# First scores, table loads and the order of chunks in a graph attention kernel on eight cores

## The diff under test

The own rows' normalisation becomes exp(-1/2 ln) on ScalarE, the square root of the bound a power on GpSimd, and one table set serves all of ScalarE's functions. The own scores of both kinds come from one product for each tile; the first scores are scaled as columns and turned into rows, in place of turned roots, copies and a product. VectorE forms the first gates. Each chunk's moments form a batch of their own, GpSimd makes half of chunk 1's h, the x loads go behind other units, and the adjacency band is laid out unit by unit in memory. The last stretch by groups takes four tiles instead of eight.

```diff
-OWN_BY_DVE = 6
+OWN_BY_DVE = 4
...
-BATCHES = [(1, 2), (2, 3), (3, 5), (5, 7), (7, 8)]
+BATCHES = [(n, n + 1) for n in range(1, 8)]
 GROUPS = [(0, 3), (3, 5), (5, 7), (7, 8)]
-WARM_FIRST, WARM_BEFORE, WARM_TURNED, WARM_BEHIND = 14, 4, 3, 4
+WARM_FIRST, WARM_BEFORE, WARM_TURNED, WARM_SCORES, WARM_BEHIND = 10, 7, 3, 1, 3
...
-            X_BEHIND = {1: 2, 3: 3, 5: 4, 6: 5, 9: 6, 12: 7}
+            X_BEHIND = {2: 2, 5: 3, 9: 4, 13: 5, 17: 6, 21: 7}
...
-                nc.gpsimd.tensor_scalar(squares[:, :], squares[:, :], 2.0 ** 100, 2.0 ** -100, ALU.min, ALU.max)\
-                    .then_inc(squares_ready, 1)
-                pool.wait_ge(bound_ready, 1)
+                link(nc.gpsimd.tensor_scalar(squares[:, :], squares[:, :], 2.0 ** 100, 2.0 ** -100, ALU.min, ALU.max))
+                link(nc.gpsimd.tensor_tensor(bound[:, :], squares[:, :], plus_half[:, :], ALU.pow))
...
+            def normalise_last_half_of_first():
+                tiles = range(TILES + HALF, 2 * TILES)
+                to = h[:, 1, HALF:TILES, :]
+                for j in tiles:
+                    ins = nc.gpsimd.tensor_scalar(h[:, 1, j - TILES, :], xs[:, j, :], scale[:, j:j + 1], shift[:, j:j + 1],
+                                                  ALU.mult, ALU.add)
+                link(ins)
+                link(nc.gpsimd.tensor_scalar(to, to, 0.0, None, ALU.max))
...
             bounds_and_flag()
-            gate_first()
+            moments(0)
             pool.wait_ge(own_h, OWN_BY_DVE)
             pool.wait_ge(own_h_last, TILES - OWN_BY_DVE)
             pool.wait_ge(own_scale, 1)
             pool.wait_ge(d_ready, 1)
             own_sources((0, FIRST_SOURCES)).then_inc(first_sources, 1)
-            moments(0)
-            pool.wait_ge(d_ready, 2)
             own_sources((FIRST_SOURCES, HALF)).then_inc(sources_ready, 1)
             scale_and_shift(0)
+            pool.wait_ge(d_ready, 2)
             own_sources((HALF, TILES)).then_inc(sources_ready, 1)
+            normalise_last_half_of_first()
+            multiply_by_a2(1, (HALF, TILES))
+            multiply_by_a2(1, (0, HALF))
             moments(1)
-            multiply_by_a2(1, (0, HALF))
-            multiply_by_a2(1, (HALF, TILES))
+            scale_sources(1)
             scale_and_shift(1)
-            scale_sources(1)
             add_to_sum(0)
             add_to_sum(1)
-            moments(2)
-            multiply_by_a2(2, (0, TILES))
-            scale_and_shift(2)
-            add_to_sum(2)
-            scale_sources(2)
-            multiply_by_a2(3, (0, TILES))
-            moments(3)
-            scale_and_shift(3)
-            add_to_sum(3)
-            scale_sources(3)
-            nc.gpsimd.tensor_scalar(x_less_one[:, :, :], xs[:, 0:TILES, :], -1.0, None, ALU.add).then_inc(x_less_ready, 1)
-            multiply_by_a2(4, (0, TILES))
-            moments(4)
-            scale_and_shift(4)
-            add_to_sum(4)
-            scale_sources(4)
-            for n in range(5, CHUNKS):
+            for n in range(2, CHUNKS):
                 multiply_by_a2(n, (0, TILES))
-                add_to_sum(n)
-                scale_sources(n)
+                if n + 1 < CHUNKS:
+                    moments(n)
+                    scale_and_shift(n)
+                if n == 2:
+                    scale_sources(n)
+                    add_to_sum(n)
+                else:
+                    add_to_sum(n)
+                    scale_sources(n)
+                if n == 3:
+                    nc.gpsimd.tensor_scalar(x_less_one[:, :, :], xs[:, 0:TILES, :], -1.0, None, ALU.add)\
+                        .then_inc(x_less_ready, 1)
             fold_sum()
             mean_in_pieces()
...
-            nc.scalar.activation(table_loads[:, 0:1], ones[:, 0:1], ACT.Sqrt)
+            nc.scalar.preload_act_table_set("natural_log_exp_and_others")
             act.wait_ge(w_a_done, 1)
             nc.scalar.copy(w_a[:, :], w_a_ps).then_inc(w_a_ready, 1)
-            nc.scalar.activation(spent[:, :], w_a_ps[:, 0:F], ACT.Square, accum_out=squares[:, :]).then_inc(squares_done, 1)
-            act.wait_ge(squares_ready, 1)
-            nc.scalar.activation(bound[:, :], squares[:, :], ACT.Sqrt, scale=float(F)).then_inc(bound_ready, 1)
-            act.wait_ge(var_ready, 1)
-            nc.scalar.activation(scale[:, 0:TILES], var[:, :], ACT.Sqrt, scale=1.0 / F).then_inc(std_ready, 1)
+            nc.scalar.activation(spent[:, :], w_a_ps[:, 0:F], ACT.Square, scale=float(F) ** 0.5, accum_out=squares[:, :])\
+                .then_inc(squares_done, 1)
+            act.wait_ge(own_mean_ready, 1)
             for t in range(OWN_BY_DVE, TILES):
                 nc.scalar.activation(h[:, 0, t, :], xs[:, t, :], ACT.Relu, bias=own_minus_mean[:, t:t + 1])\
                     .then_inc(own_h_last, 1)
-            nc.scalar.activation(table_loads[:, 1:2], ones[:, 0:1], ACT.Exp)
-            for half in range(2):
-                act.wait_ge(root_turned, half + 1)
-                nc.scalar.copy(half_of(root_rows, half), root_rows_ps[:, half, :]).then_inc(root_rows_ready, 1)
+            act.wait_ge(var_ready, 1)
+            nc.scalar.activation(ln_var[:, :], var[:, :], ACT.Ln, scale=1.0 / F).then_inc(std_ready, 1)
+            act.wait_ge(std_ready, 1)
+            nc.scalar.activation(scale[:, 0:TILES], ln_var[:, :], ACT.Exp, scale=-0.5).then_inc(own_scale, 1)
+            act.wait_ge(own_turn_done, 2)
+            nc.scalar.copy(half_of(own_turned, 1), own_turned_ps[:, 1, :]).then_inc(own_last_turned, 1)
             act.wait_ge(lift_ready, 1)
-            act.wait_ge(own_s2, 1)
-            d_and_beta((0, FIRST_SOURCES))
+            act.wait_ge(own_scores_ready, 1)
+            d_and_beta((0, HALF))
...
+                def form_gate(u, s):
+                    act.wait_ge(raw_in[u], 16)
+                    nc.scalar.activation(gate[:, u, s, :], raw[:, u, s, :], ACT.Sign).then_inc(gate_ready, 1)
+
                 for half in range(2):
-                    act.wait_ge(z_ready, half + 1)
-                    nc.scalar.activation(half_of(rbc, half), half_of(z_rows, half), ACT.Exp, bias=beta_bias[:, 0:1],
+                    act.wait_ge(s1_rows_done, half + 1)
+                    nc.scalar.activation(half_of(rbc, half), half_of(rbc, half), ACT.Exp, bias=beta_bias[:, 0:1],
                                          scale=SLOPE - 1.0).then_inc(r_ready, 1)
-                act.wait_ge(raw_in[0], 16)
-                nc.scalar.activation(gate[:, 0, 1, :], raw[:, 0, 1, :], ACT.Sign).then_inc(gate_ready, 1)
-                act.wait_ge(own_s2, 3)
-                d_and_beta((FIRST_SOURCES, TILES))
-                form_gates(1)
+                form_gate(0, 1)
+                form_gate(1, 0)
+                form_gate(1, 1)
+                act.wait_ge(own_scores_ready, 2)
+                d_and_beta((HALF, TILES))
                 form_gates(2)
                 normalise(1, 0)
                 form_gates(3)
-                normalise(1, 1)
+                form_gates(4)
                 source_factors(1)
-                for n in range(1, CHUNKS):
+                form_gates(5)
+                form_gates(6)
+                normalise(2, 0)
+                form_gates(7)
+                normalise(2, 1)
+                form_gates(8)
+                source_factors(2)
+                form_gates(9)
+                normalise(3, 0)
+                form_gates(10)
+                normalise(3, 1)
+                form_gates(11)
+                form_gates(12)
+                source_factors(3)
+                normalise(4, 0)
+                form_gates(13)
+                normalise(4, 1)
+                form_gates(14)
+                form_gates(15)
+                source_factors(4)
+                normalise(5, 0)
+                for n in range(4, CHUNKS):
...
+            link(nc.vector.tensor_tensor(total[:, :], even[:, :, 1], odd[:, :, 1], ALU.add))
+            nc.vector.tensor_scalar(own_minus_mean[:, :], total[:, :], -0.5, None, ALU.mult).then_inc(own_mean_ready, 1)
             nc.vector.tensor_tensor(dif[:, :], even[:, :, 1], odd[:, :, 1], ALU.subtract)
             nc.vector.tensor_tensor(var[:, :], even[:, :, 2], odd[:, :, 2], ALU.add)
-            link(nc.vector.tensor_tensor(total[:, :], even[:, :, 1], odd[:, :, 1], ALU.add))
-            nc.vector.scalar_tensor_tensor(dif[:, :], dif[:, :], F / 4, dif[:, :], ALU.mult, ALU.mult)
-            link(nc.vector.tensor_scalar(own_minus_mean[:, :], total[:, :], -0.5, None, ALU.mult))
-            nc.vector.scalar_tensor_tensor(var[:, :], var[:, :], F * LN_EPS, dif[:, :], ALU.add, ALU.add)\
-                .then_inc(var_ready, 1)
-
+            dve.wait_ge(own_mean_ready, 1)
             for t in range(OWN_BY_DVE):
-                nc.vector.tensor_scalar(h[:, 0, t, :], xs[:, t, :], own_minus_mean[:, t:t + 1], 0.0, ALU.add, ALU.max)\
-                    .then_inc(own_h, 1)
-            dve.wait_ge(std_ready, 1)
```

(116 more changed lines are left out.)

## The computation

```python
h = jnp.maximum(_layernorm(x, axis=-1), 0.0)       # x: 8192 x 128, eps 1e-5
Wh = h @ W                                         # W: 128 x 128
s1, s2 = Wh @ a[:128, 0], Wh @ a[128:, 0]
e = leaky_relu(s1[:, None] + s2[None, :], 0.2)
masked = where(adj > 0, e, -9e15)                  # adj: 8192 x 8192, int32
out = x + elu(softmax(masked, axis=1) @ Wh)
```

## Baseline

| | |
|---|---|
| time, median of 3 runs | 149.07 us (148.46 to 149.76) |
| the profiled execution: time, span of its slowest core | 149.08 us, 147.3 us |
| spans of the eight cores | 145.5 to 147.3 us |
| busy: TensorE, VectorE, ScalarE, GpSimd | 133.5, 109.7, 93.8, 87.7 us |
| DMA | 38.63 MB, 325 to 360 GB/s in most slices from 15 to 115 us |
| TensorE waits ahead of L841 | 8.3 us |
| h of four tiles on ScalarE (L436) | 1.64 us |
| 25 source tiles in a row (400 multiply records, in the chain that ended last from 75.10) | 44.91 us, 1.80 us each |
| power of 8 or 16 columns on GpSimd (L323) | 1.67, 2.93 us |
| one addition to the sum of h (L351) | 2.37 us |

### Its profile

One profiled execution on the slowest core, in us unless ns is written; L12 is line 12 of the kernel. 1 busy time (PEld: TensorE's weight loads), 2 busy tenths in 40 slices (PEclk: granted clock), 3 DMA queues, 4 the chain that ended last, 5 costly groups with the idle time before them and its releaser, 6 DMA issues.

```text
span 147.3 us, 2863 instructions; the slowest of 8 cores (145.5 to 147.3 us)
## 1 busy us (share of the span) xinstructions
PE 133.5 (91%) x1119; PEld 128.5 (87%) x1119; DVE 109.7 (74%) x173; ACT 93.8 (64%) x130; POOL 87.7 (60%) x121
## 2 busy tenths in 40 slices
PE   4995987767994999999999999999999999999991
PEld 3783987757994999999999999999999999999980
DVE  0958797479938999979597798699779999310453
ACT  4287536859807992998099949949995990002221
POOL 3167867199799863999989962475096807400000
PEclk9999999999999699999999999999999999999998
DMA  5899999999999999999999999999999900000111
GB/s 164 175 277 326 358 318 355 325 349 319 360 325 343 345 333 327 350 343 340 296 298 311 332 345 336 340 338 338 340 334 347 323 22 4 7 0 0 53 40 53
DMA packets 6930, 38.63 MB, mean 262 GB/s; under 512 B 768, under 2 KB 1536, under 8 KB 2944
## 3 DMA queue, kind: packets, MB, share of 16 engines
q1 hardware_dynamic: 6768, 38.34, 79.1%
q10 hardware_dynamic: 144, 0.07, 0.2%
HBM read 37.88 MB, written 0.52 MB: 261 GB/s over the span
## 4 chain that ended last, share of the span: by engine, by line
PE 46%; POOL 14%; DMA 12%; ACT 8%; DVE 8%; issue 5%; SPq 4%; POOLq 0%; DVEq 0%; ACTq 0%
PE ps L841 44%; DMA raw<-adj_t 12%; ACT gate L480 5%; POOL products L332 4%; DVE weights L636 3%; ACT h L436 3%; DVE stats L559 3%; POOL scale L323 2%; POOL x_less_one L408 2%; POOL hsum L351 2%; SPq L192 2%; POOL sources L341 1%; DVE s L566 1%; PE ps L871 1%; PE ps L862 1%
## 5 line engine op out<-in xcount | busy, mean ns | idle before, releaser
L841 PE MATMUL ps<-sources,weights 128*128 128x129 f32 x1024 | 119.5, 278 | 8.3 <-DVE weights L636 6.2
L841 PEld LDWEIGHTS ps<-sources,weights 128*128 128x128 f32 x1024 | 117.3, 194 | 10.0 <-DVE weights L636 4.9
L636 DVE SCALAR_TENSOR_TENSOR weights<-ps,beta,gate 128x1024 f32<-128x1024 f32 x63 | 78.3, 1277 | 10.2 <-ACT gate L480 9.5
L480 ACT ACTIVATE gate<-raw 128x2048 uint8<-128x2048 int32 x31 | 57.9, 1896 | 5.2 <-DMA raw<-adj_t 5.2
L332 POOL TENSOR_TENSOR products<-h,w_a 128x1024 f32<-128x1024 f32 (+1 forms) x8 | 16.7, 2092 | 13.9 <-ACT h L436 13.8
L436 ACT ACTIVATE h<-xs,shift,scale 128x128 f32<-128x128 f32 x56 | 23.0, 480 | 0.0
L341 POOL TENSOR_TENSOR sources<-h,sources 128x512 f32<-128x512 f32 x14 | 14.4, 1048 | 4.5 <-ACT beta L443 4.3
L351 POOL TENSOR_TENSOR hsum<-hsum,h 128x1024 f32<-128x1024 f32 x7 | 16.6, 2366 | 0.1
L441 ACT ACTIVATE sources<-s,d_bias,d_scale 128x8 f32<-128x8 f32 (+2 forms) x9 | 3.6, 401 | 19.7 <-DVE s L566 19.7
L566 DVE TENSOR_REDUCE s<-products 128x8 f32<-128x1024 f32 (+1 forms) x8 | 8.6, 1081 | 6.1 <-POOL products L332 6.1
L559 DVE BATCH_NORM_STATS2 stats<-xs 128x6 f32<-128x128 f32 x60 | 13.2, 278 | 0.0
(11 more groups left out here) (88 smaller groups left out, 70.5 us busy)
## 6 DMA issues: line engine op xcount, KB each, us to landing
raw<-adj_t SPq DMA_DIRECT2D x31, 1024.0 KB, 12.2
xs<-x SPq DMA_DIRECT2D x7, 512.0 KB, 16.3
raw<-adj_t SPq DMA_DIRECT2D x2, 512.0 KB, 9.2
xs<-x SPq DMA_DIRECT2D x2, 256.0 KB, 3.0
out<-late SPq DMA_DIRECT2D x2, 128.0 KB, 1.7
out<-late SPq DMA_DIRECT2D x1, 192.0 KB, 1.9
wta<-w_ta ACTq DMA_DIRECT2D x1, 65.0 KB, 3.1
wf<-w SPq DMA_DIRECT2D x1, 64.0 KB, 12.7
```

Source lines behind the costliest of these rows:

```text
L480: nc.scalar.activation(gate[:, u % GATE_SLOTS, :, :], raw[:, u % RAW_SLOTS, :, :], ACT.Sign)\
L636: nc.vector.scalar_tensor_tensor(weights[:, j % WT_SLOTS, :], rbc, beta[:, j:j + 1], gate[:, u % GATE_SLOTS, s, :], ALU.max, ALU.mult)\
L841: return nc.tensor.matmul(acc[g][:, t - first, :], weights[:, j % WT_SLOTS, t * P:(t + 1) * P], sources[:, j, :], start=j == 0 and t == fi ...
```

## Forecast, written ahead of the run

TensorE was taken to bound the kernel, gains coming only from the start or gaps up to 46.14. The sum was 149.07 - 1.6 - 1.0 + 0.4 = 146.9; predicted 146.7 us, range 143.8 to 149.2.

## Measured

New time over old: 1.0273, so slower.

The changed kernel took 153.28 us (152.59 to 153.79, four runs) where the kernel before took 149.22 us (148.46 to 149.76). The ratio is 1.0273, with a 95% interval of 1.0210 to 1.0336. The forecast was 146.7 us.

The account below looks back on a forecast made before the run.

Parts of the forecast that it names:

- The start brings nothing: Start of TensorE's work at 15.09: perhaps 1 us sooner, not kept, as gates of tiles 6 and 7 wait until 25.39.
- Tile 13 at 44.5 us: Chain to weights 13: from 39.7, products 2.35, chunk 2's reduction 1.22 and weights 1.28 reach 44.5 us.
- The term for gates 6: ScalarE's step between chunk 2's power and shift, reaching 34.0, and half of h: gates 6 last until 34.5.
- Another transfer late: Strongest way to end slower: gates 3 or 4 arrive 3 us late, about 150.3 us; slower by over 1%: chance 0.11.
- A gain of 1.6 us over 46.14: TensorE at tile 13: resumes at 44.5 where before it resumed at 46.14 after a wait of 1.98; 1.6 us gained.
- The clock gives 1 us back: Granted clock of 0.94 from 30 to 60 us may recover, by about 1 us.
- The short last stretch costs 0.4 us: Kernel's end: grouping over four sources instead of eight leaves less work to hide divisions and copies, about 0.4 us back.
- No later stall through GpSimd's seven batches: After tile 13: seven batches cost GpSimd about 12 us a chunk against 14.4 us of multiplies, so no later stall.

## Looking back

### Why the prediction was wrong

The forecast was 146.7 us (its terms add up to 146.9), and the kernel took 153.28. The main cause of the measured slowdown is the place of two instruction groups in ScalarE's order. TensorE cannot start source tile 13 before VectorE has reduced the products of chunk 2's normalised rows (h). The change puts both halves of this h behind the gates of adjacency units 6 and 7, where before they stood behind units 4 and 5. With the first half put ahead of unit 6's gates and the second ahead of unit 7's, and nothing else touched, the kernel took 149.48 us, a ratio of 1.007 to the kernel before instead of 1.027.

- **The start brings nothing.** The forecast said that a start about 1 us earlier would be lost in the wait for tile 13. The start was not earlier: TensorE's products began at 16.0 us before and 16.6 after (medians of the cores). But the time at tile 13 did not follow the start, as forecast. TensorE stood 4.1 us at tile 13, where it had stood 2.0.
- **Tile 13 at 44.5 us.** This was the step that failed first. The chain was the right one: gates 6, half of h, gates 7, the other half, products, reduction, weights. The term for gates 6 was too small. It had them end at 34.5, as if the unit were there when ScalarE came to it. On the profiled core ScalarE stood idle for 2.39 us until the unit landed at 34.5, the gates ended at 36.4, and tile 13 started at 46.3. What had been missed is that the reordering makes ScalarE's h wait for a transfer that it does not need.
- **Another transfer late.** The forecast's strongest way to end slower was that gates 3 or 4, ahead of chunk 1's exponentials, come 3 us late, for about 150.3 us (its own sum plus 3 us is 149.9). That did not happen: these exponentials, forecast to end at 30.0, ended at 29.2 on the profiled core, and at 28.9 to 30.9 over the eight. The late transfer was that of unit 6, and the time lay above this rival's too.
- **A gain of 1.6 us over 46.14.** The figure of before came from the core with the longest span. Its tile 13 was the latest of the eight; the median was 44.55. Against that, a start at 44.5 would have been no gain at all. The changed kernel was at 46.14 in the median.
- **The clock gives 1 us back.** It gave none. The 0.94 on which this rested was that of one core; from 40 to 50 us six of the eight cores had 1.00 before, and only one after. On the profiled core the mean granted clock was 0.74 in the ten microseconds that hold the longer wait and 0.92 in the next ten. With thirty small products added in the wait and tile 13 as late as in the changed kernel, it took 151.5 us, 0.87 points less (intervals just touching; 1.36 us less in the traces), with 0.83 and 1.00. By the Trainium skill, TensorE: Matmul & The Clock Gate, Part 1, a gate sets this clock by how busy the array has been recently; the trace agrees. In the comparison with before the clock is not an extra loss, since the kernel before loses as much in the same stretch, at small waits after tile 13 (0.49 and 0.80 us on most cores): 73.7 us against 73.8 from tile 13 to behind tile 52.
- **The short last stretch costs 0.4 us.** This term was mis-sized by a factor of five, as far as the traces show. From behind tile 52 to VectorE's last instruction it took 25.5 us before and 27.5 after, so 2.0 us. Four records of 0.11 us, between a group's end and its turn, do not cover a division and a scaling of 0.7 us. Three such waits come to 0.94 us; the rest of the 2.0 us is not taken apart. No run got them back: with the stretch over eight sources, the same part took 26.9 to 27.5 us in three variants of the changed kernel, as waits for weights took the place of those for turns.
- **No later stall through GpSimd's seven batches.** The forecast put 12 us of GpSimd's work for a chunk against 14.4 us of multiplies. TensorE indeed never waited between tile 13 and the last stretch, but it used up a lead. The lap from one chunk's exponentials on ScalarE to the next was 12.7 us before in each of the last three; after, it was 15.3, 14.7 and 13.9, twice above TensorE's 14.4. The last weights ended at 128.5 instead of 124.8, and the sum of h was folded at 119.5 instead of 115.8. The short stretch, which needs both later, hides that. With the long stretch put back by itself the kernel took 152.38 us, not the 151.2 expected, since TensorE now waited once or twice 0.7 us for weights. With ScalarE's order put back as well it took 151.21 us, more than the 149.48 with the short stretch, because TensorE waited up to 2.8 us for the sum. So with ScalarE's order as changed the two lengths came out about the same (ratios 1.0273 and 1.0246, intervals overlapping), and with the order put back the short one was the better. It also means that the order's 2.0 points hold for the short stretch; with the long one it gave 0.45.
- **What makes the laps longer** is in part VectorE's reduction, moved behind a chunk's fifth weights from behind its fourth. Put back, with the two other edits, the three laps took 42.0 us together instead of 43.9 (38.2 before), the last weights came 1.7 us earlier, and the time was 150.58 instead of 151.21 us, a difference within the noise. With the short stretch it changed nothing (149.17 against 149.48 us). The other 3.8 us are not tried by a run. In the traces the statistics of later chunks now stand among the weights in two of these three laps, which had none before, and with the early reduction ScalarE still waits 2.64 us for the scores in those two and 1.87 in the third, where it waited 1.87 in all before. For GpSimd's shift, for which it did not wait in these laps before, ScalarE waits 2.25 us in the first of them in the changed kernel.

Of the 2.7 points, the order takes 2.0. The remaining 0.7 are not taken apart by a run. The traces have parts of them that nearly cancel: once the order is put back, tile 13 starts 1.2 us earlier than before (43.4 against 44.55), the stretch to behind tile 52 is 0.5 us shorter and the last one 2.0 us longer. They leave 0.35 us at VectorE's last instruction, while the time differs by 1.2 us. Most of the rest lies outside the cores' spans. The time is 1.8 us above the longest span in the kernel before (148.3 and 146.5, medians) and 2.6 us in the run with the order put back (149.5 and 146.9). Why is open. The new memory layout, the spread of the x loads, and the change's first steps were not tried by themselves.

### What to carry to other kernels

In a kernel whose engines work in a fixed order, an instruction inherits every wait of what stands ahead of it. Before moving work behind a step that waits for a transfer, look up when that transfer lands, and whether the work needs it. An engine that never waits can still be using up its lead: compare the laps of its supply with its own time for a chunk. Compare a start or a wait over all cores, not on the one that the page shows. And a tail that is made shorter or longer must be judged together with when its inputs come: here undoing it alone gave back little, since TensorE then waited for weights that came 3.7 us later than before.

### What the runs showed of the hardware that was not expected

- Thirty bf16 products of 256 columns put into an idle stretch of TensorE took 3.44 us and gave back 1.3 us (0.87 points of the ratio, 1.36 us in the traces), although TensorE went on no earlier behind it: 46.22 against 46.14 us. The granted clock was 0.83 instead of 0.74 there on the profiled core.
- A GpSimd power of a single column took 0.57 us and one of eight columns 1.66 us.
- On some cores of one run the first x rows landed at 3.8 us and on others at 6.5 us. TensorE's first products started between 14.9 and 19.1 us, and none of this reached tile 13, which all eight cores of the changed kernel started within 0.6 us of each other (45.83 to 46.41).
